# Expert blocks: index columns copied one block ahead, and one semaphore per gathered slot

**Profiler page.** How to read it: one execution, slowest core, us unless ns; L and a number is a source line. 1 busy time by engine, 2 the same in 40 slices (tenths; PEclk the granted TensorE clock), 3 DMA queues, 4 the chain that set the end, 5 groups by cost and what they waited for, 6 DMA issues and landing times.

```text
span 293.0 us, 5472 instructions
## 1 busy us (share of the span) xinstructions
PE 206.7 (71%) x1401; PEld 189.0 (65%) x1401; DVE 192.9 (66%) x604; ACT 125.8 (43%) x343; POOL 156.2 (53%) x249
## 2 busy tenths in 40 slices
PE   0274239899998878502057989589898999989850
PEld 0242136799997767402056978588897999989840
DVE  7889863367878873584325887448776776757840
ACT  2122821344443333120335765437754555544730
POOL 7799920312222221957760777665766666564740
PEclk9999999999999995655559999899999999999995
DMA  4100000001111110116279723581111111191100
GB/s 102 19 8 0 1 0 1 2 0 42 45 42 45 43 34 11 42 42 170 47 168 238 193 61 101 149 243 28 52 35 60 56 55 55 53 236 50 29 22 3
DMA packets 15699, 18.94 MB, mean 65 GB/s; under 512 B 2913, under 2 KB 12786, under 8 KB 15680
## 3 DMA queue, kind: packets, MB, share of 16 engines
q1 hardware_dynamic: 12384, 12.88, 15.9%
q0 software_dynamic: 3296, 5.85, 8.0%
HBM read 13.87 MB, written 5.43 MB: 66 GB/s over the span
## 4 chain that ended last, share of the span: by engine, by line
PE 32%; DVE 20%; POOL 16%; issue 12%; DMA 8%; ACT 5%; POOLq 2%; ACTq 1%; DVEq 1%
PE bank L1491 28%; DMA hs<-rows,gr 7%; POOL whl L748 5%; POOL out_dram L736 3%; POOL oh_lo L693 3%; POOL hs L722 2%; PE bank L1588 2%; DVE qt L1235 2%; POOL prm L538 1%; DVE st L1247 1%; PE bank L1534 1%; DVE kt L1219 1%; PE bank L1666 1%; DMA prm<-qparams_dram,ids 1%; DVE mv L1253 1%
## 5 line engine op out<-in xcount | busy, mean ns | idle before, releaser
L1491 PE MATMUL bank<-xh,whl 128*128 128x256 f32 x360 | 57.6, 286 | 5.0 <-DVE xh L1427 5.0
L1491 PE MATMUL bank<-whl,hh 128*128 128x384 f32 x180 | 56.9, 381 | 0.0
L1491 PEld LDWEIGHTS bank<-xh,whl 128*128 128x128 f32 x360 | 50.9, 192 | 6.8 <-issue 4.5
L687 POOL TENSOR_TENSOR hl<-zt,hh 96x384 fp32r<-96x384 f32 x16 | 15.7, 998 | 59.7 <-ACT hh L868 59.7
L1491 PE MATMUL bank<-whl,hl 128*128 128x192 f32 x180 | 45.7, 254 | 0.0
L722 POOL DMA_INDIRECT hs<-rows,gr x32 | 34.5, 1079 | 19.2 <-POOL gr L718 14.3
L1452 DVE SCALAR_TENSOR_TENSOR hl<-bank,hh 128x512 fp32r<-128x512 f32 x45 | 30.6, 691 | 21.5 <-ACT hh L947 21.3
L736 POOL DMA_INDIRECT out_dram<-sa,sr x30 | 30.6, 1019 | 25.0 <-DVE sa L1475 12.3
L947 ACT ACTIVATE hh<-bank 128x512 fp32r<-128x512 f32 x45 | 25.9, 589 | 38.5 <-PE bank L1491 38.5
L1491 PEld LDWEIGHTS bank<-whl,hh 128*128 128x128 f32 x180 | 34.7, 193 | 1.5 <-DVE hl L1452 0.2
L1491 PEld LDWEIGHTS bank<-whl,hl 128*128 128x128 f32 x180 | 35.3, 196 | 0.0
(11 more groups left out here) (317 smaller groups left out, 485.7 us busy)
## 6 DMA issues: line engine op xcount, KB each, us to landing
raw<-wo_dram SPq DMA_DIRECT2D x7, 576.0 KB, 6.0
raw<-wi_dram SPq DMA_DIRECT2D x7, 384.0 KB, 3.3
raw<-wi_dram SPq DMA_DIRECT2D x14, 192.0 KB, 5.1
rows<-row SPq DMA_DIRECT2D x8, 303.0 KB, 3.0
hs<-rows,gr POOLq DMA_INDIRECT x32, 3.0
out_dram<-sa,sr POOLq DMA_INDIRECT x30, 2.4
wq_in<-qkv_wT_dram SPq DMA_DIRECT2D x1, 432.0 KB, 4.1
pw<-proj_w_dram SPq DMA_DIRECT2D x1, 144.0 KB, 4.1
```

The source lines that it names most:

```text
L687: g.tensor_tensor(zl[0:G2, h, :], zt[:, h, :], zh[0:G2, h, :].bitcast(F32), ALU.subtract)\
L1491: return t_.matmul(o, l, r_, start=start, stop=stop)
```

**Starting point.**

- median of 3 runs: 293.9 us (291.15 to 294.36)
- profiled execution: its own time: 294.8 us
- its span: 293.0 us
- mean granted TensorE clock: 0.914
- expert blocks in it: 15 (30 scatters, one per slot)

**Task.**

```python
def _L0_ffn_ref(hidden_states, router_w, wi, wo):          # d = 192, D_FF = 768, E = 8
    x = hidden_states.reshape(-1, d)
    probs = softmax(x @ router_w)
    p, e_idx = max(probs), argmax(probs)
    ...
    combine = mask * p[:, None]
    def body(acc, ew):                                     # over the experts
        Wi_e, Wo_e, w_e = ew
        h = relu(x @ Wi_e) @ Wo_e
        return (acc + w_e[:, None] * h, None)
...
h = h + _L0_attn_ref(_layernorm(h), ...)
h = h + _L0_ffn_ref(_layernorm(h), ...)
```

**Patch.** GpSimd copies the index columns of the next block behind the DMAs of this one, for gathers and for scatters, and waits before it until the DMAs that read the same columns last have ended. Each slot of `hs` gets its own semaphore: VectorE's normalisation waits for slot 0 alone and ScalarE's for slot 1 alone. The tables have two more columns, filled with 0, for the copy behind the last block.

```diff
--- before.py
+++ after.py
@@ -278,8 +278,8 @@
         tl = sb("tl", [P, TILES, E])
         gidf = sb("gidf", [P, NTILE])
         sidf = sb("sidf", [P, NTILE])
-        gid = sb("gid", [P, NTILE], I32)
-        sid = sb("sid", [P, NTILE], I32)
+        gid = sb("gid", [P, NTILE + ST], I32)
+        sid = sb("sid", [P, NTILE + ST], I32)
         be = sb("be", [1, NBLK, E])
         bef = sb("bef", [1, NBLK])
         blk_expert = sb("blk_expert", [1, NBLK], I32)
@@ -402,7 +402,7 @@
         s_gidx = sem("s_gidx")
         s_issue = sem("s_issue")
         s_sidx = sem("s_sidx")
-        s_hs = [sem(f"s_hs{i}") for i in range(2)]
+        s_hs = [[sem(f"s_hs{i}_{k}") for k in range(ST)] for i in range(2)]
         s_res = sem("s_res")
         s_xn = sem("s_xn")
         s_xa = sem("s_xa")
@@ -506,7 +506,8 @@
             sp.wait_ge(s_plan, 1)
             block(0, 0, True)
             end = sp.value_load(last_pair[0:1, 0:1], min_val=0, max_val=NBLK // 2 - 1 - LAST_MIN) + LAST_MIN
-            sp.wait_ge(s_hs[0], 16 * ST)
+            for s_ in range(ST):
+                sp.wait_ge(s_hs[0][s_], 16)
             block(0, 1, True)
             with sp.Fori(1, end + 1) as j:
                 for r in range(2):
@@ -707,6 +708,14 @@
             lane_rows(0, range(TG))
             lane_rows(1, range(TG, POOL_TILES))
 
+            def gather_rows(r, b):
+
+                g.tensor_copy(gr[r][:, :], gid[:, bass.ds(ST * b, ST)]).then_inc(s_gidx, 1)
+
+            def scatter_rows(r, b):
+
+                g.tensor_copy(sr[r][:, :], sid[:, bass.ds(ST * b, ST)]).then_inc(s_sidx, 1)
+
             def gather(j, r, first=False):
 
                 b = 2 * j + r
@@ -715,20 +724,20 @@
                     pool.wait_ge(s_xa, 2 * b - 2)
                     pool.wait_ge(s_exp, 2 * b - 2)
                     pool.wait_ge(s_res, b - 1)
-                g.tensor_copy(gr[r][:, :], gid[:, bass.ds(ST * b, ST)]).then_inc(s_gidx, 1)
                 pool.wait_ge(s_gidx, b + 1)
                 pool.sem_inc(s_issue, 1)
                 for s_ in range(ST):
                     g.indirect_dma_start(out=hs[r][:, s_, :], out_offset=None, in_=rows,
                                          in_offset=bass.IndirectOffsetOnAxis(
                                              ap=gr[r][:, s_:s_ + 1].bitcast(U32), axis=0),
-                                         bounds_check=TOKENS - 1, oob_is_err=False).then_inc(s_hs[r], 16)
+                                         bounds_check=TOKENS - 1, oob_is_err=False).then_inc(s_hs[r][s_], 16)
+                for s_ in range(ST):
+                    if not (first and r == 0):
+                        pool.wait_ge(s_hs[1 - r][s_], 16 * (j + r))
+                gather_rows(1 - r, b + 1)
 
             def scatter(j, r, first=False):
                 b = 2 * j + r
-                if not first:
-                    pool.wait_ge(s_fin[r], 16 * ST * j)
-                g.tensor_copy(sr[r][:, :], sid[:, bass.ds(ST * b, ST)]).then_inc(s_sidx, 1)
                 pool.wait_ge(s_sidx, b + 1)
                 for s_ in range(ST):
                     pool.wait_ge(s_yr, 2 * ST * b + 2 * s_ + 2)
@@ -738,6 +747,9 @@
                                              ap=sr[r][:, s_:s_ + 1].bitcast(U32), axis=0),
                                          in_=yr[r][:, s_, :], in_offset=None, bounds_check=TOKENS - 1,
                                          oob_is_err=False).then_inc(s_fin[r], 16)
+                if not (first and r == 0):
+                    pool.wait_ge(s_fin[1 - r], 16 * ST * (j + r))
+                scatter_rows(1 - r, b + 1)
 
             def low_down(r, b, opening=False):
 
@@ -764,11 +776,13 @@
             pool.wait_ge(s_tab, 1)
             for r in range(2):
                 pool.wait_ge(s_rows[r], 16 * B // 2)
+            gather_rows(0, 0)
             gather(0, 0, True)
             low_down(0, 0, True)
             gather(0, 1, True)
             last, two = last_blocks(pool)
             pool.wait_ge(s_sid, 1)
+            scatter_rows(0, 0)
             pairs(pool, block, last, two)
             pool.wait_ge(s_fin[0], 16 * ST * (last + 1))
             pool.wait_ge(s_fin[1], 16 * ST * (last + two))
@@ -891,7 +905,7 @@
 
             def normalise(j, r, b, opening=False):
 
-                act.wait_ge(s_hs[r], 16 * ST * (j + 1))
+                act.wait_ge(s_hs[r][ST - 1], 16 * (j + 1))
                 if not opening:
                     act.wait_ge(s_x, b - 1)
                 h_ = hs[r][:, ST - 1, :]
@@ -900,8 +914,10 @@
                 a.activation(xn[r][:, ST - 1, P:256].rearrange("p (a j) -> p a j", a=2),
                              ap(h_, P, [[0, 2], [1, 64]]), ACT.Identity, bias=nm, scale=rs).then_inc(s_xa, 1)
 
-            def keep_rows(r, b, opening=False):
-
+            def keep_rows(j, r, b, opening=False):
+
+                for s_ in range(ST - 1):
+                    act.wait_ge(s_hs[r][s_], 16 * (j + 1))
                 if not opening:
                     act.wait_ge(s_exp, ST * b - ST)
                     act.wait_ge(s_pr, b - 1)
@@ -953,7 +969,7 @@
                 if not (tail and r == 1):
                     split_slots(1 - r, b + 1)
                     high_down(1 - r, b + 1, opening)
-                    keep_rows(1 - r, b + 1, opening)
+                    keep_rows(*nxt, b + 1, opening)
 
 
             a.activation(first_exp[:, :], half_pi[:, :], ACT.Exp)
@@ -962,7 +978,7 @@
             act.wait_ge(s_tab, 1)
             normalise(0, 0, 0, True)
             split_slots(0, 0)
-            keep_rows(0, 0, True)
+            keep_rows(0, 0, 0, True)
             last, two = last_blocks(act)
             pairs(act, block, last, two)
 
@@ -992,6 +1008,8 @@
             ch.step(d.memset(wa[:, :].bitcast(F32), 0.0))
             ch.step(d.memset(wb[:, :].bitcast(F32), 0.0))
             ch.step(d.memset(term_sign[:, :], 1.0))
+            ch.step(d.memset(gid[:, NTILE:], 0))
+            ch.step(d.memset(sid[:, NTILE:], 0))
             for i in range(2):
                 ch.step(d.memset(qt[i][G2:P, :, :], 1.0))
                 ch.step(d.memset(dm[i][G2:P, :, :], DEN_EPS / (P - G2)))
@@ -1361,10 +1379,10 @@
                 ch.link(d.tensor_copy(lane_f[:, :], Q0[:, 0:NTILE]))
                 ch.link(d.scalar_tensor_tensor(gidf[:, :], Q0[:, NTILE:2 * NTILE], float(P), lane_f[:, :],
                                                ALU.mult, ALU.add))
-                ch.link(d.tensor_scalar(gid[:, :], gidf[:, :], -1.0, 0.0, ALU.add, ALU.max))
+                ch.link(d.tensor_scalar(gid[:, 0:NTILE], gidf[:, :], -1.0, 0.0, ALU.add, ALU.max))
                 v.sem_inc(s_tab, 1)
                 ch.link(d.tensor_scalar(sidf[:, :], gidf[:, :], 0.0, float(OUT_OF_BOUNDS), ALU.is_equal, ALU.mult))
-                ch.link(d.scalar_tensor_tensor(sid[:, :], sidf[:, :], -1.0, gidf[:, :], ALU.add, ALU.add))
+                ch.link(d.scalar_tensor_tensor(sid[:, 0:NTILE], sidf[:, :], -1.0, gidf[:, :], ALU.add, ALU.add))
                 v.sem_inc(s_sid, 1)
 
             keys(0)
@@ -1409,7 +1427,8 @@
 
             def prepare(j, r, b, opening=False):
 
-                v.wait_ge(s_hs[r], 16 * ST * (j + 1))
+                for s_ in range(ST - 1):
+                    v.wait_ge(s_hs[r][s_], 16 * (j + 1))
                 if not opening:
                     v.wait_ge(s_x, b - 1)
                 for s_ in range(ST - 1):
```

**Forecast.** TensorE was taken to bound the expert blocks where fed, and GpSimd's late gathers at expert changes to starve it; 6.0 + 0.7 - 1.5 us gave about 5 us at best, 4 us likely: 290.0 us forecast, between 286.5 and 293.5.

**Effect.** Change in run time: -3.1%.

| | before | after |
|---|---|---|
| median | 293.67 us (4 runs, 291.15 to 294.36) | 285.17 us (4 runs, 282.12 to 286.40) |
| ratio of the times | | 0.9694, 95% interval 0.961 to 0.9778 |
| profiled execution: its time, its span | 294.8 us, 293.0 us | 282.12 us, 280.4 us |
| first transposes of the expert part | 147.92 us | 144.98 us |
| from there to the last block's down products | 130.36 us | 120.91 us |

The account below looks back on a forecast made before the run.

Parts of the forecast that it names:

- the sum: Whole kernel: 6.0 + 0.7 - 1.5 us, about 5 us saved at best, 4 us likely.
- 6.0 us of stalls removed: Four transposes taking in gathered rows after 165 us: of 6.5 us that TensorE stood idle, 6.0 us go.
- 0.7 us in the opening: Block 1's second gather, among weight transfers: issued about 0.6 us sooner, it saves 0.5 to 1 us; 0.7 us entered the total.
- 1.5 us that return as other waits: TensorE: 1.5 us of removed stalls come back as waits on xh or weights; xh's 3.4 us perhaps grow by 1 us.
- TensorE is the limit wherever it is fed, and waits for gathered rows at new experts: Expert blocks: about 7.5 us each when fed; idle 6.5 us after 165 us and 2.18 us before, on late gathers.
- The change takes no work from GpSimd, it takes the wait between copy and DMA: GpSimd's queue: both 0.2 us copies stay; idle of 0.90 us (first gather) and 1.00 us (scatter) behind copies goes.
- 1.0 us net per round: GpSimd's round of about 9.6 us: loses 1.3 us of waiting, gets back some 0.3 us for semaphore waits and copies' issue.
- 2 us off the 3.2 us stall: Two GpSimd rounds, 161.89 us to the gather at 180.93 us, take about 2 us off TensorE's 3.2 us stall.
- Most of the two stalls of about 1 us, and the 0.63 us one: TensorE's smaller waits for gathered rows: most of the two of about 1 us and the 0.63 us one go.
- 0.5 to 1 us of the 2.18 us stall at block 1: TensorE at 157.97 us: second gather, 7.76 us in flight, issued about 0.6 us sooner, saves 0.5 to 1 us.
- Slot 0's own semaphore gives little: Normalisation of gathered rows: little gain, no size given, since transposes need both slots and ScalarE's slot comes last.
- The other side: GpSimd's wait for previous gathers holds back weight splits and TensorE in six new experts: 296 us; slower by over 1%, 0.05.

**Why the prediction was right in its cause and too small in its size.**

The main cause of the measured gain: in blocks whose expert is new, GpSimd's queue of gather, weight split (the low part of the new down weights, 2.7 us) and scatter was the slowest ring of the pipeline, and each index copy in it kept its DMA from starting for about 1.1 us in all. With the copies one block ahead, TensorE's waits for gathered rows fell from 9.3 to 1.5 us. With the copies moved and the semaphores left alone the kernel took 284.6 us, against 285.2 us with both and 293.7 us before; with only one of the two copies moved it took 289.4 us (the gather's) and 289.8 us (the scatter's). With 1.6 us of idle work put back in that queue at new experts only, the ratio to the kernel before was 1.0 again; with the same work in blocks that keep their weights it stayed at 0.978.

The step that failed is the sum. It read 6.0 us of stalls removed, 0.7 us in the opening, less 1.5 us that return as other waits: about 5 us at best (5.2), and then 4 us as likely, with no term for the 1.2 us between. The same terms in the two profiles: 5.9 us, 1.8 us, and 0.8 us returned. What it put at nothing came on top: 1.6 us of TensorE time that the lower clock had cost behind the longest stall, and 0.8 us in small parts. That makes 9.45 us between these two profiles, where the medians differ by 8.5 us.

Point by point:

- "TensorE is the limit wherever it is fed, and waits for gathered rows at new experts": right. Blocks that took 7.5 us before take 7.5 us after; the gain is in the others.
- "The change takes no work from GpSimd, it takes the wait between copy and DMA": right. GpSimd's busy time is 156.9 us, 156.2 us before. The Trainium skill, page "Perfetto Trace Analysis", section "Per-instruction lifecycle: what the profiler-reported window actually captures", says that a semaphore's wait and its propagation lie outside the window that is shown for an instruction. The trace agrees in so far as a copy shown as 0.2 us had 0.9 us of idle time behind it, 1.1 us up to its DMA.
- "1.0 us net per round" of GpSimd: right for the round, too small for the path to the awaited gather. The prediction set each first DMA's wait behind its copy against 0.3 us and then took 0.3 us off for added waits. Measured: from the end of the split to the scatter 1.12 us became 0.17 us, from the end of the scatter to the gather 1.10 us became 0.36 us, and the gather's copy adds 0.15 us ahead of the split: 0.95 + 0.74 - 0.15 = 1.5 us. From one first gather to the next it was less, 1.0 to 1.1 us (9.96 and 9.62 us before, 8.84 and 8.58 us after), because the second gather held GpSimd for 1.78 and 1.52 us after the change instead of 1.0 us; why is not known.
- "2 us off the 3.2 us stall": the stall went altogether. From the start of the weight split two rounds earlier to the last gather ahead of that stall it took 19.04 us before (161.89 to 180.93) and 15.70 us after (157.34 to 173.04), 3.3 us less where 2 were forecast; with one copy moved it took 17.5 us, whichever copy it was. Contention helped as well: before, that gather was issued at 180.93 us among weight transfers issued from 179.40 to 184.66 us, and work on its rows began 4.75 us later; after, it was out at 173.04 us and those transfers began at 174.63 us. A gather of the kernel before with quieter DMA engines landed in 2.66 us, so about 2 us of the stall may be slow transfer, an estimate. How the gain divides between the shorter queue and this was not measured.
- "Most of the two stalls of about 1 us, and the 0.63 us one": one of the two went (1.06 us) and the 0.63 us one too, but the other, 0.85 us at block 5, was 1.17 us after the change. That the stalls behind block 1 came to 5.9 us, as the 6.0 us forecast, is in part luck: 1.2 us too little on the longest, and a stall that was to go and stayed.
- "0.5 to 1 us of the 2.18 us stall at block 1": 1.8 us less of waiting and 1.9 us less of time there (10.05 to 8.13 us from block 0's first transposes to block 1's). How much of this is the gather's copy stays open. With that copy alone moved the wait was 0.35 us, yet the interval was only 0.44 us shorter; the wait shrank mostly because the matmuls ahead of it took 7.66 us at a granted clock of 0.54, against 6.27 us at 0.71 before. With both copies moved the interval was 8.13, 8.39 and 8.90 us in three kernels with the copies in the same order there, and the second gather's rows were worked on 6.2 to 7.3 us after its issue, against 7.8 to 8.0 us in the kernels that moved one copy or none.
- "1.5 us return as other waits": 0.8 us did, on xh.
- What was not in the sum at all: TensorE's clock. Behind the 3.18 us stall the next down products ran at a mean granted clock of 0.67 and took 1.64 us longer than after the change. In this pair of profiles the removed stall is worth itself plus that.
- "Slot 0's own semaphore gives little": right. With the semaphores alone the ratio was 1.0034, interval 0.9987 to 1.008. The Trainium skill, page "DMA: Bandwidth & Descriptors", section "Why a DMA increments its semaphore by 16 and not by 1", asks for one semaphore per slot in flight, so that one DMA's counts can't stand for another's. Here every wait before the change was for the full count of both slots, and a semaphore for each slot changed no time.
- The other side, GpSimd held back by waiting for a gather to land: it did occur once, 1.34 us before a copy in the opening, in front of a wait of 4.97 us that it had to sit through anyway.

**What to carry to other kernels.**

A tiny copy that makes an index ready for a DMA on the same queue costs the queue its full round trip (1.1 us here, at 0.2 us busy); place it behind the DMAs of the block before, and count it by the distance from the end of the work ahead to the start of the DMA. Look for it in the stretches where that queue is the slowest ring, even if the engine is only half busy over the whole span, and count everything in the ring: moving the scatter's copy, for which nobody waits, was worth as much as moving the gather's. When a stall of TensorE is priced, look at the granted clock behind it too, and judge a change by the time between two fixed points of the work as well as by the wait: at block 1 the wait fell by 1.83 us with the gather's copy alone, and the time by 0.44 us.

**What the hardware showed that was not expected.**

TensorE's clock fell behind some stalls of the expert part and not behind others, among kernels that differ in little. Windows of the down products behind the longest stall, gather's copy ahead alone (idle 2.72 us) and scatter's copy ahead alone (idle 2.36 us):

```profile
183.50:188.70 5.20, 5.20 (x27) 5.07 (x25) 3.12 (x8) 2.06 (x9) 3.31 (x7) 0.67 0.59 184
```

```profile
182.20:185.80 3.60, 3.60 (x26) 3.46 (x25) 3.10 (x8) 2.03 (x9) 2.18 (x3) 1.00 0.55 165
```

The same down products took 5.2 us in one and 3.6 us in the other; the kernels before (idle 3.18 us) and with the semaphores alone (3.24 us) had granted clocks of 0.67 and 0.66 there. The Trainium skill, page "TensorE: Matmul & The Clock Gate", section "What's actually happening", has two levels, 2.4 and 1.2 GHz. The timeline agrees: behind the stall of the kernel before, matmuls of 384 columns, with one of 192 between them, start 0.53 us apart (189.00 and 189.53 us) and later in the same stretch 0.28 us apart (191.50 and 191.78 us). So 0.36 us less of stall, in this comparison, went with 1.6 us less of matmul time. One profile of each kernel is what this rests on, and that of the scatter's copy ahead alone is of its fastest execution, 286.0 us of 286.0 to 293.1; whether the clock fell in its slower ones is not known.

The clock differed in the opening too, behind a stall of 8.1 to 8.8 us before block 0 in every kernel. In the interval from block 0's first transposes to block 1's, the same matmuls took between 6.16 us (kernel after, granted clock 0.66) and 7.66 us (gather's copy ahead alone, 0.54).
